# Order of the work between attention and the long convolution in a decoder layer on one core

**Profile.** The page is one execution under the profiler, slowest core; times in us unless marked ns, Lnnn a source line. Parts: engine busy times, 40 slices in busy tenths (PEclk is TensorE's granted clock), DMA queues, the critical chain, the costliest instruction groups (busy, mean ns, idle before and its releaser), DMA issues.

```text
span 743.5 us, 13822 instructions
## 1 busy us (share of the span) xinstructions
PE 627.4 (84%) x4290; PEld 452.9 (61%) x4290; DVE 549.1 (74%) x1337; ACT 400.4 (54%) x1068; POOL 370.3 (50%) x300
## 2 busy tenths in 40 slices
PE   1767888788888856499999999999679999999980
PEld 0455566565666634377777777777568885555430
DVE  3768878888888767888877877878867645666385
ACT  4798888797899842122222222212436864577433
POOL 1000033121331345389999999999514644356433
PEclk9899999999999877799999999999998899999996
DMA  8999979999999140038322123122109511554383
GB/s 340 358 281 287 277 181 151 154 170 140 166 146 154 50 156 1 0 101 176 91 91 100 63 83 108 63 71 79 63 4 197 142 51 64 167 168 151 105 290 130
DMA packets 68891, 103.55 MB, mean 139 GB/s; under 512 B 3888, under 2 KB 40752, under 8 KB 68336
## 3 DMA queue, kind: packets, MB, share of 16 engines
q1 hardware_dynamic: 58240, 83.73, 45.6%
q0 software_dynamic: 10608, 19.29, 11.2%
HBM read 91.94 MB, written 50.45 MB: 192 GB/s over the span
## 4 chain that ended last, share of the span: by engine, by line
PE 62%; DVE 22%; ACT 6%; issue 5%; DMA 3%; POOL 1%; SPq 0%; DVEq 0%; POOLq 0%; ACTq 0%
PE ps L1895 25%; PE ps L1966 5%; PE ps L2087 5%; DVE probs L1145 5%; PE ps L1899 3%; PE ps L1715 3%; PE ps L1672 3%; PE ps L2108 2%; PE ps L1706 2%; PE ps L1939 2%; ACT probs L769 2%; PE ps L1728 1%; PE ps L2131 1%; DVE small L1033 1%; DMA wstage<-wqkv_t 1%
## 5 line engine op out<-in xcount | busy, mean ns | idle before, releaser
L1895 PE MATMUL ps<-kvh,toep 128*128 128x512 f32 x558 | 186.6, 416 | 9.7 <-DVE kvl L1342 9.7
L883 ACT ACTIVATE kvh<-kv 128x1024 fp32r<-128x1024 f32 x64 | 54.2, 848 | 172.0 <-POOL kv L596 170.7
L596 POOL TENSOR_TENSOR kv<-x1T,ctxT 128x1024 f32 (+1 forms) x63 | 124.5, 1997 | 22.2 <-PE ps L1899 13.0
L1895 PEld LDWEIGHTS ps<-kvh,toep 128*128 128x128 f32 x558 | 105.8, 190 | 45.8 <-issue 24.2
L769 ACT ACTIVATE probs<-probs,small 128x128 f32<-128x128 f32 (+1 forms) x256 | 112.5, 445 | 13.1 <-DVE small L1145 13.1
L1895 PE MATMUL ps<-kvl,toep 128*128 128x512 f32 x279 | 110.1, 394 | 0.0
L1350 DVE TENSOR_TENSOR prod<-ps,ctxT 128x2048 f32<-128x2048 f32 x32 | 73.3, 2291 | 39.3 <-PE ps L1899 39.3
L1145 DVE CUSTOM_DVE_ANT_0 probs<-ps,maskb 128x128 f32<-128x128 f32 (+1 forms) x256 | 73.2, 351 | 24.2 <-PE ps L1706 23.1
L1360 DVE TENSOR_REDUCE red<-prod 128x256 f32<-128x2048 f32 x32 | 73.1, 2286 | 2.3
L1715 PE MATMUL ps<-ident,probs 128*128 128x128 f32 x384 | 59.7, 296 | 17.9 <-DVE qkT L1130 10.2
L605 POOL TENSOR_TENSOR kvl<-kv,kvh 128x512 fp32r<-128x512 f32 x32 | 62.8, 1963 | 6.5 <-ACT kvh L883 4.4
(11 more groups left out here) (212 smaller groups left out, 1251.1 us busy)
## 6 DMA issues: line engine op xcount, KB each, us to landing
slot_dram<-kpad SPq DMA_DIRECT2D x1, 17476.0 KB, 152.3
toep_dram<-k_dram SPq DMA_DIRECT2D x1, 16384.0 KB, 71.6
toep<-toep_dram SPq DMA_DIRECT2D x16, 1024.0 KB, 5.3
w<-w_t POOLq DMA_DIRECT2D x3, 2048.0 KB, 17.9
slot_x<-slot_dram SPq DMA_DIRECT2D x39, 128.5 KB, 2.1
ctxT<-ctx_t SPq DMA_DIRECT2D x1, 4096.0 KB, 30.0
yg<-y_dram SPq DMA_DIRECT2D x16, 256.0 KB, 3.7
out<-orow SPq DMA_DIRECT2D x16, 256.0 KB, 2.4
```

Source lines behind the costliest of these rows:

```text
L596: nc.gpsimd.tensor_tensor(kv[:, s, mc:mc + 2, :].rearrange("p c (b j i) -> p (c b) j i", b=B, i=FI), over_i(filter_cols(x1T, h)[:, rows, : ...
L883: nc.scalar.activation(kvh[:, s, mc, :], kv[:, s, mc, :], ACT.Copy).then_inc(kvh_ready, 1)
L1895: last = nc.tensor.matmul(bank(s * C + lc), toep[:, q, hh % 2, part, block_], moving[:, s, mc, :], start=mc == 0 and n == 0, stop=mc == lc ...
```

**Timings so far.**

- median of three runs: 745.51 us
- the profiled execution's own time: 745.21 us
- its span in the trace: 743.5 us
- busy: TensorE, VectorE, ScalarE, GpSimd: 627.4, 549.1, 400.4, 370.3 us
- last weighing of attention ends (PE L1728): 266.78 us
- first filter's products begin, end: 288.02, 297.34 us
- second filter's end (PE L1899): 316.75 us
- a filter in the loop, TensorE, from end to end: 7.03 us
- two high products in the middle of a filter in the loop (PE L1895): 0.62 us
- a filter in the loop, VectorE (L1350, L1360, L1342): 2.29 + 2.29 + 1.22 us
- skip term of one tile of the last batch, VectorE, from start to start: 6.84 us

**Computes.**

```python
# x, ctx: (8, 256, 512) f32
x = layernorm(x + attn(x))              # 16 heads, causal; rows rounded to 8 bits and weights to three values
x = layernorm(x + xattn(x, ctx))        # 32 filters of length 512
x = layernorm(x + moe(x))               # 8 routed experts, the best 2 for a token, and one shared

# xattn, H = 32 filters, 8 channels for each, v and x2 = ctx, L = 512
kv = vr[:, :, :, None, :] * x2r[:, :, None, :, :]
y = irfft(rfft(kv, n=2 * L) * rfft(k, n=2 * L), n=2 * L)[..., :L]      # causal convolution with filter h
y = y + kv * skip
out = einsum('bhijl,bhil->bhjl', y, x1r)
```

**Change tried.** It moves work and takes none away:

- The x1T transposes and copies of batch 6 leave the last batch's end for the epilogue: the transpose of tile 0 stands ahead of the transposes of the attention output, that of tile 1 behind them, both copies behind ScalarE's attnT copy.
- GpSimd's two skip products of batch 6 wait until tile 0 of the last batch is rounded (oq_ready); VectorE's sum of them moves from between the two tiles' scales to behind the first kv; GpSimd's spreading product moves behind the kv of filter 1.
- In the epilogue TensorE transposes x1 of tile 0 ahead of the projection of tile 1.
- VectorE takes the low parts of filter 1 at once, and the last batch's two skip terms behind the reduction of filter 0 and that of filter 7. GpSimd's additions to convT wait for the second term only from filter 15 on.
- Every filter takes its 18 products with high parts first and then its 9 with low parts, and waits for the low parts only between the two.

```diff
@@ -115,7 +115,8 @@
 PROLOGUE = [("xqT", 0), ("rs", 0), ("qk", 0), ("qk", 1), ("qk", 2), ("v", 0), ("v", 1)]
-EPILOGUE = [("aT", 0), ("aT", 1), ("oqT", 0), ("proj", 0), ("oqT", 1), ("proj", 1), ("x1T", 0), ("x1T", 1)]
+EPILOGUE = [("x1T_before", 0), ("aT", 0), ("aT", 1), ("x1T_before", 1), ("oqT", 0), ("proj", 0), ("oqT", 1), ("x1T", 0),
+            ("proj", 1), ("x1T", 1)]
@@ -381,7 +382,7 @@
         first_order = work_order({}, {**FRONT, 2: FRONT[2] + [("sum", 1)]})
-        order, last_order = work_order(TAIL, FRONT) + LAST, work_order(TAIL, {}) + LAST
+        order, last_order = work_order(TAIL, FRONT) + LAST, work_order(TAIL, {})
@@ -542,11 +543,11 @@
-            def skip_term(j, w):
+            def skip_products(j, w, kind="x1T"):
                 for t in range(TB):
-                    pool.wait_ge(w_free[w.side("x1T", t)], w.after("x1T", t))
+                    pool.wait_ge(w_free[w.side(kind, t)], w.after(kind, t))
                 cols = ds(j * N, N)
@@ -556,6 +557,9 @@
                                         ALU.mult).then_inc(skprod_ready, 1)
+
+            def skip_spread(j):
+                cols = ds(j * N, N)
                 pool.wait_ge(wskip_ready, j + 1)
@@ -574,10 +578,12 @@
             with pool.Fori(2, B) as b:
-                skip_term(b - 2, work_banks(b - 1, False, False))
+                skip_products(b - 2, work_banks(b - 1, False, False))
+                skip_spread(b - 2)
                 root1(b - 1)
                 x1_store(b - 1)
-            skip_term(B - 2, work_banks(B - 1, False, True))
+            pool.wait_ge(oq_ready, B)
+            skip_products(B - 2, epilogue, "x1T_before")
@@ -608,7 +614,7 @@
-                    pool.wait_ge(skip_ready, B + 1)
+                    pool.wait_ge(skip_ready, B)
                 pool.wait_ge(red_ready, h + 1)
@@ -620,6 +626,7 @@
             build_kv(1, 1, False)
+            skip_spread(B - 2)
             low_part(1, 1)
@@ -637,7 +644,12 @@
             load_experts(w13, w13_t, 0, W13_EARLY, w13_in)
-            with pool.Fori(1, FH // 4 - 1) as r:
+            with pool.Fori(1, FH // 8) as r:
+                for hh in range(4):
+                    filter_step(r * 4 + hh, hh % 2, False)
+
+            pool.wait_ge(skip_ready, B + 1)
+            with pool.Fori(FH // 8, FH // 4 - 1) as r:
                 for hh in range(4):
@@ -819,8 +831,8 @@
-            def x1T_copy(j, t, w):
-                side = w.side("x1T", t)
+            def x1T_copy(j, t, w, kind="x1T"):
+                side = w.side(kind, t)
                 act.wait_ge(x1T_ready, j * TB + t + 1)
@@ -851,7 +863,7 @@
                         round_weights(3)
-                    if q == 3 and not first:
+                    if q == 3 and not first and not final:
                         for t in range(TB):
@@ -871,6 +883,8 @@
             attnT_copy(B - 1, 1)
+            for t in range(TB):
+                x1T_copy(B - 2, t, epilogue, "x1T_before")
@@ -1300,7 +1314,6 @@
             tile_rows(0)
-            skip_sum(B - 2)
             tile_scales(1)
@@ -1334,6 +1347,7 @@
             build_first_kv()
+            skip_sum(B - 2)
             tile_normalise(1)
@@ -1389,14 +1403,17 @@
             low_parts(0, 0)
-            last_skip_term(0)
-            last_skip_term(1)
             low_parts(1, 1)
...
             reduce_filter(0, 0, True)
+            last_skip_term(0)
             reduce_filter(1, 1, True)
-            with dve.Fori(1, FH // 2 - 1) as r:
+            with dve.Fori(1, FH // 8) as r:
+                for s in range(2):
+                    reduce_filter(r * 2 + s, s, True)
+            last_skip_term(1)
+            with dve.Fori(FH // 8, FH // 2 - 1) as r:
                 for s in range(2):
@@ -1758,9 +1775,9 @@
-            def transpose_x1(j, t, w):
-                side = w.side("x1T", t)
-                pe.wait_ge(w_free[side], w.before("x1T", t))
+            def transpose_x1(j, t, w, kind="x1T"):
+                side = w.side(kind, t)
+                pe.wait_ge(w_free[side], w.before(kind, t))
                 for c in range(C):
@@ -1809,7 +1826,7 @@
                                 front_v(t, w)
-                        if not first:
+                        if not first and not final:
                             pe.wait_ge(xn_ready, b)
@@ -1836,33 +1853,51 @@
             batch(B - 1, False, True, work_banks(B - 2, False, False))
+            pe.wait_ge(xn_ready, B - 1)
+            transpose_x1(B - 2, 0, epilogue, "x1T_before")
             transpose_attn(B - 1, epilogue)
-
-            for t in range(TB):
-                pe.wait_ge(oq_ready, B + t)
-                transpose_oq(B - 1, t, epilogue)
-                project(t, epilogue)
+            transpose_x1(B - 2, 1, epilogue, "x1T_before")
+
+            pe.wait_ge(oq_ready, B)
+            transpose_oq(B - 1, 0, epilogue)
+            project(0, epilogue)
+            pe.wait_ge(oq_ready, B + 1)
+            transpose_oq(B - 1, 1, epilogue)
             pe.wait_ge(xn_ready, B)
             transpose_x1(B - 1, 0, epilogue)
-
-            def first_filter():
+            project(1, epilogue)
+
+            def filter_head(h, s, q, k, middle=None, late=None):
+
                 terms = [(lc, mc) for lc in range(C) for mc in range(min(lc + 1, C - 1))]
                 for low in (False, True):
-                    if low:
-                        pe.wait_ge(xn_ready, B + 1)
-                        transpose_x1(B - 1, 1, epilogue)
+                    if low and middle is not None:
+                        middle()
                     for lc, mc in terms:
...
                         if (lc, mc) == (0, 0):
-                            pe.wait_ge(kvl_dve if low else kvh_ready, 1)
+                            if low:
+                                pe.wait_ge(kvl_dve, h + 1)
+                            else:
+                                pe.wait_ge(kvh_ready, h * 2 + 1)
                         if (lc, mc) == (2, 2):
-                            pe.wait_ge(kvl_pool if low else kvh_ready, 1 if low else 2)
+                            if low:
+                                pe.wait_ge(kvl_pool, h + 1)
+                            else:
+                                pe.wait_ge(kvh_ready, h * 2 + 2)
+                        if low and (lc, mc) == (C - 1, 0):
+                            pe.wait_ge(kv_ready, h * 2 + 2)
+                            if late is not None:
+                                late()
                         for part, moving in (((0, kvl),) if low else ((0, kvh), (1, kvh))):
-                            nc.tensor.matmul(bank(lc), toep[:, 0, 0, part, block_], moving[:, 0, mc, :],
+                            nc.tensor.matmul(bank(s * C + lc), toep[:, q, k, part, block_], moving[:, s, mc, :],
                                              start=mc == 0 and part == 0 and not low, stop=low and mc == lc)
-                pe.wait_ge(kv_ready, 2)
-                nc.tensor.matmul(bank(C - 1), diag_t[:, 0, 0, :], kv[:, 0, C - 1, :], start=False,
+                nc.tensor.matmul(bank(s * C + C - 1), diag_t[:, q, k, :], kv[:, s, C - 1, :], start=False,
                                  stop=True).then_inc(filtered, 1)
+
+            def last_tile():
+                pe.wait_ge(xn_ready, B + 1)
+                transpose_x1(B - 1, 1, epilogue)
@@ -1873,32 +1908,11 @@
                         pe.wait_ge(prod_ready, h - 1)
-                    if first and hh == 0:
-                        first_filter()
-                        continue
                     if first and hh == 1:
...
                             pe.wait_ge(w_free[side], epilogue.earlier(side) + WorkBanks.uses(EPILOGUE, side))
-                    for lc in range(C):
-                        if lc == 0:
-                            pe.wait_ge(kvl_dve, h + 1)
-                        if lc == 2:
-                            pe.wait_ge(kvl_pool, h + 1)
-                        if lc == C - 1:
-                            pe.wait_ge(kv_ready, h * 2 + 2)
-                            if between is not None and hh == 3:
-                                between()
-                        for mc in range(min(lc + 1, C - 1)):
-                            block_ = slice((lc - mc) * P, (lc - mc + 1) * P)
-
-                            for n, (part, moving) in enumerate(((0, kvh), (1, kvh), (0, kvl))):
-                                last = nc.tensor.matmul(bank(s * C + lc), toep[:, q, hh % 2, part, block_],
-                                                        moving[:, s, mc, :], start=mc == 0 and n == 0,
-                                                        stop=mc == lc and n == 2)
-
-                    last = nc.tensor.matmul(bank(s * C + C - 1), diag_t[:, q, hh % 2, :], kv[:, s, C - 1, :],
-                                            start=False, stop=True)
-                    last.then_inc(filtered, 1)
+                    filter_head(h, s, q, hh % 2, last_tile if first and hh == 0 else None,
```

(1 more changed line is left out.)

**Estimate beforehand.** One chain through all engines was taken to bound the kernel up to the filter loop, TensorE the loop; savings of 18.4 us less 3 and 1 us given back, net 14 us, took 745.5 to 731.5 us, 728 to 737.5 in 8 of 10 cases.

**Outcome.** Run time went down by 0.57%.

The changed kernel takes 742.06 us (median of 20 runs, 737.79 to 747.55) against 746.25 us for the kernel before (20 runs, 741.34 to 752.03): a ratio of 0.9943, with a 95% interval of 0.9922 to 0.9964. It is faster by 4.2 us, where 14 us were forecast. The profiled execution took 744.17 us, its span is 742.4 us.

What follows compares the result with a forecast made beforehand.

Steps and rivals of the forecast that it cites:

- the give-back: Filter loop: each skip term, 6.8 us, stands between two reductions and stalls TensorE, 3 us for the first, 1 us for the second.
- Ahead of the first filter: From the last half of attention to the first filter: x1T copies, rounding and x1T transpose moved, sum 6 us saved.
- The copies: Last half of attention waits for ScalarE's two x1T copies (1.08 us) and their transposes; undone, about 1.7 us saved.
- the rounding: Ahead of the first filter: 1.89 us beside GpSimd's skip product, 0.48 without; the product moves behind it, 1.4 us saved.
- the transpose: Last batch's x1T transpose no longer stands behind a projection of 1.89 us; with its copies about 2.9 us saved.
- Between the first two filters: TensorE's 9.71 us idle, while VectorE computes both skip terms before the second head's low parts, goes; slower clock, 2.7 us, too.
- VectorE's slack: Filter loop: two PSUM halves let VectorE be late by about 4.7 us; only what is over stalls TensorE.
- High parts first: Product order in the filter loop: costs TensorE nothing, since low parts are not waited for there.
- the strongest way to end slower: New waits inside every head cost 0.42 us twice in 31 heads, 26 us, giving 757 us; chance of slower 0.04.

**Why the prediction was wrong: the give-back was 12.5 us, not 4.**

**The main cause.** The change ends the second filter 16.55 us earlier and gives 12.50 us of it back in the filter loop, which leaves 4.05 us in the traces and 4.2 us in the medians. It is given back because the last batch's two skip terms now run on VectorE in the middle of the loop, where GpSimd is busy nearly all the time (11.75 of the 12 us from 348 to 360), and VectorE's instructions with two operands in SBUF wait there for GpSimd's. Two runs show both halves of that. With both terms left out the kernel took 729.65 us (ratio 0.9783) and the loop lost nothing. With both terms in place and half of GpSimd's kv work given to ScalarE it took 730.81 us (ratio 0.9791) and the loop lost nothing either. So neither VectorE's 5.8 us in each filter nor the terms' own arithmetic is too much; it is their meeting with GpSimd that is.

**The sum, term by term.**

- Ahead of the first filter 6 us were forecast; the first filter ended 4.2 us earlier (293.17 against 297.34). The copies, the rounding (0.49 us instead of 1.89) and the transpose moved as foretold: from the beginning of attention's last weighing to the first filter's products it took 16.5 us instead of 22.1. The last weighing itself began 0.7 us later (266.62 against 265.92; in the seven traces it lies between 264.44 and 268.70). The high products then ran faster (4.37 us instead of 5.96, at a granted clock of 1.00 instead of 0.72), TensorE reached the low ones before they were there, and waited 2.0 us for them, since VectorE, beside GpSimd, took 2.9 us for the low part (2.3 before) and 1.5 us for the scaling ahead of it (0.55 before).
- Between the first two filters 9.7 us of idle time and 2.7 us of slow clock were forecast, 12.4 us; from the end of the first to the end of the second filter it took 19.41 us before and 7.03 after, 12.4 us. This term was right.
- The give-back was forecast as 3 us for the first skip term and 1 us for the second. This is the step that failed: the loop lost 12.50 us. TensorE stalled by 2.29 us for the first term, which is near the 3 us, by 2.22 us for a low part two filters later, and by 3.96 us for the second term; and twice, behind a stall, its products took 1.86 us more, which the forecast had put at nothing. Leaving out both terms took 12.4 us off the changed kernel's median, leaving out the first alone 6.2 us. In the length of the loop the second term alone costs 7.8 us and the first adds 4.6.

Of the 14.4 us that the terms of the forecast make, the traces show 4.05. The give-back accounts for 8.5 us of the difference and the part ahead of the first filter for 1.8.

**What was mis-sized in it.** A term was taken as a block of 6.8 us and VectorE's slack as 4.7 us, as if VectorE were nearly on time again when the second term came. In the changed kernel the terms were no longer than that (6.4 and 5.2 us). What failed is the catching up. Once VectorE is late, its low part falls together with GpSimd's kv: from 1.22 us it goes to 2.04 to 2.79 us in six filters between the two terms, and to 5.67 us in one, which makes the stall of 2.22 us. 2.29 + 2.29 + 2.5 is 7.1 us, and TensorE's pace is 7.03 us, so that VectorE was still late when the second term came. Ahead of it the changed kernel shows VectorE starting its multiplication at 338.21, 345.24 and 352.25 us, 7.03 us apart, and each time 3.2 us behind the end of its filter (334.96, 341.99 and 349.03). A term of 5.2 us on top of 3.2 us, less 4.7 us of slack, is 3.7 us, near the 3.96 us measured.

Being on time would not have made the second term cheap, for the length of a term is no constant either. With the first term left out and VectorE on time, the four instructions of the second took 11.0 us, and TensorE waited 5.71 us; with half of GpSimd's kv gone the same four took 3.0 us.

**High parts first.** Every filter now takes its high products first and waits for the low parts only behind them. The forecast gave this nothing, since low parts are not waited for in the loop. It was right that it costs nothing: a filter still takes 7.03 us, so that the strongest way to end slower, 26 us for new waits inside every filter, did not come about. It missed that the change itself makes low parts late. With the old order of products and everything else of the change the kernel took 746.18 us, ratio 1.0019, and the loop 4.9 us more; TensorE waited 6.20 and 5.30 us for low parts. Nearly all of the measured gain hangs on this part, though not because it shortens anything: it hides 4.9 us of the lateness that the moved skip terms bring.

**Moving the terms behind the first reduction.** With both terms ahead of VectorE's first reduction the loop is 4.6 us shorter than in the changed kernel, and the ratio is 0.9912. There is one stall of 6.14 us with 1.8 us of slower products behind it, and VectorE has then caught up: its next low parts take 1.22 us each.

The wait is also what the Trainium skill, "SBUF — State Buffer", section "Who interferes with whom", leads one to expect: a VectorE instruction with two inputs in SBUF contends with a GpSimd instruction that reads SBUF, and a `tensor_reduce` does not. The traces agree: the term's sum took 0.69 us in every run that had it, and the multiplication, which takes one of its inputs from PSUM, 2.28 to 2.29 us. The Trainium skill, "SBUF — State Buffer", section "Summary: rules for kernel authors", has the one that issues second blocked until the first finishes. Here the measurement differs, and it decides: the product of 6.33 us outlasted the GpSimd instruction that ran when it began and three further ones.

What stays open: why VectorE got its turn behind one instruction of GpSimd in some places and behind four in that one was not tried. Nor was it tried what decides whether TensorE's clock falls behind a stall: it did behind 2.29 us, and did not behind 2.22 us. The stretch from the end of the last filter to the end of the span, 217.2 us in the changed kernel's trace and 214.2 us before, has no explanation here beyond its spread from trace to trace.

**What to carry to other kernels.**

An instruction's duration beside a busy neighbour is no property of the instruction: before work moves to another place on the same engine, read how long its instructions take with the neighbour idle and with it busy, and price it by what is running at the new place. Slack is to be counted with the same care, since an engine that slips may slip into a collision that takes away the slack with which it was to recover. And when the chain ahead of a loop is shortened, look for the engine that had been waiting there unnoticed: its work now has to fit into the loop.

**What the runs showed of the hardware.**

- VectorE's product of two SBUF operands of 128x512 took 0.69 us with GpSimd idle, 0.8 to 2.5 us with it busy in most places, and 6.33 us once. The product with one operand in PSUM (2.28 to 2.29 us) and the sums (0.69 us for 128x512) did not change. A scaling of one 128x512 tensor by small factors did: 1.89 us beside GpSimd and 0.48 us without it.
- TensorE's clock is at 2.4 GHz in the loop where nothing stalls: 1.00 of it was granted from 299 to 376 us with half of GpSimd's kv taken away. Of the three stalls of the changed kernel two were followed by slower products and one was not. Behind a wait of 2.29 us the granted clock was 0.72 over the next 6.0 us, part of them at 1.2 GHz, and the filter took 1.86 us more. Behind 3.96 us it was 0.72 over 6 us too, while during that wait itself it still showed 1.00. Behind 2.22 us, in the middle of a filter, it stayed at 1.00. These rows of the windows view of the changed kernel (stretch, length, busy time and instructions of each engine, granted clock, DMA share, GB/s) show it:

```profile
309.50:315.50 6.00, 5.99 (x19) 4.79 (x20) 6.00 (x3) 1.69 (x2) 6.00 (x4) 0.72 0.00 0
...
331.70:336.00 4.30, 4.23 (x17) 3.15 (x18) 4.18 (x3) 0.00 (x0) 2.61 (x3) 1.00 1.19 195
363.10:367.00 3.90, 0.00 (x0) 0.00 (x0) 3.74 (x4) 0.57 (x1) 3.90 (x3) 1.00 0.54 197
367.00:373.00 6.00, 5.97 (x19) 4.76 (x20) 5.96 (x4) 1.12 (x2) 4.01 (x3) 0.72 0.20 68
```

So a short stall of TensorE can cost more than its own length: the filter ended 4.15 us later for 2.29 us and 5.82 us later for 3.96 us, but only 2.5 us later for 2.22 us.
